# Feed-forward norm: the first groups' inverse roots ahead of the last group's logarithm, with two function loads repeated

**Profile.** The page is one execution under the profiler, slowest core; times in us unless marked ns, Lnnn a source line. Parts: engine busy times, 40 slices in busy tenths (PEclk is TensorE's granted clock), DMA queues, the critical chain, the costliest instruction groups (busy, mean ns, idle before and its releaser), DMA issues.

```text
span 526.9 us, 12230 instructions
## 1 busy us (share of the span) xinstructions
PE 453.6 (86%) x4284; PEld 365.1 (69%) x4284; DVE 348.3 (66%) x1105; ACT 356.0 (68%) x1007; POOL 267.3 (51%) x249
## 2 busy tenths in 40 slices
PE   6687889988997699999984998996899999994973
PEld 3456778886776588888863776775688888863752
DVE  2666445548899777777643555998677777635474
ACT  2334434342996888878878475996888788877664
POOL 6652430001343666666651565980866666542791
PEclk9989999997998999999998798997999999997996
DMA  8442400000232322223382000333122222210002
GB/s 256 138 99 43 82 1 0 1 2 0 109 130 86 128 82 83 82 83 89 87 184 46 0 1 33 128 120 111 42 83 81 83 81 83 83 41 0 0 2 80
DMA packets 42185, 37.71 MB, mean 72 GB/s; under 512 B 21986, under 2 KB 28428, under 8 KB 42124
## 3 DMA queue, kind: packets, MB, share of 16 engines
q1 hardware_dynamic: 42124, 36.92, 23.8%
HBM read 27.47 MB, written 9.44 MB: 70 GB/s over the span
## 4 chain that ended last, share of the span: by engine, by line
PE 40%; DVE 31%; ACT 9%; issue 5%; POOL 5%; DVEq 0%; POOLq 0%; ACTq 0%
DVE big L1197 8%; PE ps L682 6%; PE ps L714 6%; PE ps L552 4%; DVE ss L1152 3%; DVE qk_all L1140 3%; DVE ss L1146 3%; PE ps L693 3%; PE ps L770 3%; PE ps L772 3%; PE ps L771 3%; DVE nmax L1037 3%; DVE ot L1209 3%; PE ps L572 2%; ACT big L903 2%
## 5 line engine op out<-in xcount | busy, mean ns | idle before, releaser
L903 ACT ACTIVATE big<-big,smax 128x128 f32<-128x128 f32 x256 | 99.3, 391 | 21.0 <-DVE smax L1197 21.0
L430 POOL TENSOR_TENSOR big<-qk_all,scaled 128x1024 f32<-128x1024 f32 x32 | 77.0, 2406 | 53.9 <-DVE big L1174 23.6
L453 POOL TENSOR_TENSOR big<-big,sinv 128x1024 f32<-128x1024 f32 x32 | 60.7, 1897 | 38.0 <-DVE sinv L1203 38.0
L659 PE MATMUL ps<-ident,big 128*128 128x128 f32 x256 | 64.9, 293 | 8.2 <-DVE big L1174 2.5
L1197 DVE CUSTOM_DVE_ANT_0 big<-ps,mask,qinv 128x128 f32<-128x128 f32 x240 | 67.7, 347 | 4.2 <-PE ps L682 1.1
L659 PEld LDWEIGHTS ps<-ident,big 128*128 128x128 f32 x256 | 37.2, 145 | 16.8 <-issue 10.5
L903 ACT ACTIVATION_READ_ACCUMULATOR big<-big,smax 128x1 f32 x256 | 48.3, 189 | 0.0
L417 POOL CAST hs_hi<-x 128x128 fp32r<-128x128 f32 x16 | 4.6, 290 | 75.2 <-DVE x L1080 54.9
L572 PE MATMUL ps<-qk_all,big 128*128 128x128 f32 x272 | 37.6, 283 | 5.2 <-DVE big L231 2.7
L693 PE MATMUL ps<-ident,big 128*128 128x128 f32 x256 | 38.9, 274 | 3.5 <-POOL big L453 1.8
L845 ACT ACTIVATE big<-ps,bias 128x129 f32<-128x129 f32 (+15 forms) x16 | 18.7, 1168 | 34.4 <-DVE bias L1040 34.4
(11 more groups left out here) (162 smaller groups left out, 1251.1 us busy)
## 6 DMA issues: line engine op xcount, KB each, us to landing
v_dram<-v_tmp SPq DMA_DIRECT2D x32, 256.0 KB, 2.0
vs<-v_dram SPq DMA_DIRECT2D x32, 256.0 KB, 2.8
vm<-v_dram SPq DMA_DIRECT2D x62, 128.0 KB, 3.1
scaled<-in_xpos SPq DMA_DIRECT2D x8, 512.0 KB, 6.5
qk_all<-in_rope SPq DMA_DIRECT2D x4, 512.0 KB, 8.9
wqkv<-in_w_qkv SPq DMA_DIRECT2D x2, 768.0 KB, 4.2
big<-in_x SPq DMA_DIRECT2D x4, 256.0 KB, 8.2
out<-qk_all SPq DMA_DIRECT2D x4, 256.0 KB, 2.3
```

The costliest lines, as they stand in the source:

```text
L430: g.tensor_tensor(tc[u].rearrange("p (s h) d -> p s h d", s=2), qk_all[:, t].rearrange("p (s h) d -> p s h d", s=2), scaled[:, 0, :, t:t + ...
L453: g.tensor_tensor(pr.rearrange("p (b k) -> p b k", b=8), sc[u].rearrange("p (b k) -> p b k", b=8), sinv[:, :, None].to_broadcast([P, 8, P] ...
L659: mm(ps[:, bank, P * g:P * (g + 1)], cos[:, c:c + P], ident[:], is_transpose=True, start=True, stop=False)
L903: act_fn(sc[u][:, P * c:P * (c + 1)], sc[u][:, P * c:P * (c + 1)], ACT.Exp, scale=-1.0, bias=smax[:, u, c:c + 1], accum_out=ssum[:, c:c + ...
```

**Starting point.**

| what | value |
|---|---|
| time, median of 3 (lowest to highest) | 529.58 us (528.02 to 530.99) |
| the profiled execution's own time | 528.71 us |
| its span | 526.9 us |
| mean granted TensorE clock | 0.952 |
| busy: TensorE, VectorE, ScalarE, GpSimd | 453.6, 348.3, 356.0, 267.3 us |
| first up-projection matmul, layer 0 and layer 1 | 290.35 and 484.07 us |
| second group's first up-projection matmul | 297.12 and 489.67 us |
| step of an up-projection matmul of 512 columns in the chain, first 12 of layer 0, then later | 0.43 us, then 0.23 us |

**Task.**

```python
x = x + o @ wo                       # end of local attention
h = shift_token(x)
mu = h.mean(-1, keepdims=True)
var = h.var(-1, keepdims=True)
h = (h - mu) / jnp.sqrt(var + 1e-05) * lg + lb
h = h @ w1 + b1
a, g = jnp.split(h, 2, axis=-1)
h = a * jax.nn.gelu(g, approximate=False)
x = x + h @ w2 + b2
```

**Modification.** The centred copies of the norm move from ScalarE to VectorE (each behind its square). After three logarithms ScalarE loads Exp, makes the first three inverse roots with the last two squares and the first high part between them, loads Ln again for the last two logarithms, loads Exp again for the last root, and then loads Gelu. The first group's low part moves from GpSimd to VectorE. TensorE takes the variance of part 0 one step sooner, ahead of the centring of part 2, those of parts 1 and 2 sooner too, and waits for the last two logarithms only ahead of the third chunk of the first group.

```diff
@@ -486,7 +486,6 @@
                     pool.wait_ge(s_fl, 2)
                     g.tensor_tensor(fin[64:128, a:N], x0[64:128, a + 1:N + 1], xb[64:128, a + 1:N + 1], ALU.add).then_inc(s_fl, 1)
                     pool.wait_ge(s_fl, 3)
-                hn_low(0)
                 hn_low(1)
                 for j in range(GROUPS):
                     if l == DEPTH - 1 and j == GROUPS - 1:
@@ -747,16 +746,16 @@
                         pe.wait_ge(s_exp, 8 * TILES * (l + 1))
                         centred(1)
                     if t == TILES + 1:
-                        variance(0)
                         variance(1)
+                        variance(2)
                     if t >= 2:
                         project_out(t - 2, T - 2, T + 2 if ahead else TILES * (l + 1))
                     if 1 <= t <= TILES:
                         transpose_probs(t - 1, T - 1, 1)
                     if t == TILES + 1:
-                        variance(2)
                         centred(3)
                     if t == TILES:
+                        variance(0)
                         centred(2)
                 each_tile(-1, TILES + 2, step)
                 centred(4)
@@ -764,7 +763,7 @@
                 variance(4)
 
 
-                pe.wait_ge(s_ln, len(FFN_NORM_PARTS) * (l + 1))
+                pe.wait_ge(s_ln, len(FFN_NORM_PARTS) * l + 3)
                 def one_pass(o, w, x, start, stop):
 
                     mm(o, w[0], x[0], start=start, stop=False)
@@ -776,6 +775,8 @@
                     h = (hn_hi[:, part], hn_lo[:, part])
                     pe.wait_ge(s_nlo, J + 1)
                     for c, (o, m) in enumerate(CHUNKS):
+                        if j == 0 and c == 2:
+                            pe.wait_ge(s_ln, len(FFN_NORM_PARTS) * (l + 1))
                         after(pe, s_gu, 3 * (J - 1) + c + 1)
                         for bank, f, semaphore in ((2 * c, HID + o, s_g), (2 * c + 1, o, s_a)):
                             one_pass(ps[0:m, bank, :], (w1_hi[:, f:f + m], w1_lo[:, f:f + m]), h, True, True).then_inc(semaphore, 1)
@@ -909,11 +910,10 @@
                     act_fn(pt2[:, 512 * b:512 * (b + 1)], ps[:, 4, :], ACT.Copy).then_inc(s_pte, 1)
 
 
-                def save_centred(n):
+                def square_centred(n):
                     _, a, b = FFN_NORM_PARTS[n]
                     act.wait_ge(s_cp, len(FFN_NORM_PARTS) * l + n + 1)
                     act_fn(sqf[:, P * a:P * b], norm_part(n), ACT.Square).then_inc(s_sqf, 1)
-                    act_fn(hc[:, P * a:P * b], norm_part(n), ACT.Copy).then_inc(s_hc, 1)
 
                 def variance_log(n):
                     _, a, b = FFN_NORM_PARTS[n]
@@ -930,7 +930,7 @@
                     if t == -1:
                         nc.scalar.preload_act_table(ACT.Exp)
                     if t == TILES:
-                        save_centred(0)
+                        square_centred(0)
                     if t >= 1:
                         save_pt(t - 1, T - 1, 0)
                     if 0 <= t < TILES:
@@ -940,8 +940,8 @@
                     if t == TILES - 1:
                         nc.scalar.preload_act_table(ACT.Ln)
                     if t == TILES:
-                        save_centred(1)
-                        save_centred(2)
+                        square_centred(1)
+                        square_centred(2)
                 each_tile(-1, TILES + 1, step)
 
                 def hn_high(j):
@@ -965,17 +965,25 @@
                     act_fn(y_out[:, 4 * j:4 * j + 4, :].rearrange("p t d -> p (t d)"), ps[:, 7, :], ACT.Copy).then_inc(s_fcopy, 1)
 
 
-                for j in range(3):
-                    variance_log(j)
-                save_centred(3)
-                save_centred(4)
-                variance_log(3)
-                variance_log(4)
-                for j in range(GROUPS):
+                def inverse_root(j):
                     part = slice(GROUP * j, GROUP * (j + 1))
                     act.wait_ge(s_ln, len(FFN_NORM_PARTS) * l + (j + 1 if j < 3 else 5))
                     act_fn(rs[:, part], rs[:, part], ACT.Exp, scale=-0.5).then_inc(s_rs, 1)
+
+                for j in range(3):
+                    variance_log(j)
+                nc.scalar.preload_act_table(ACT.Exp)
+                inverse_root(0)
+                square_centred(3)
+                square_centred(4)
+                inverse_root(1)
                 hn_high(0)
+                inverse_root(2)
+                nc.scalar.preload_act_table(ACT.Ln)
+                variance_log(3)
+                variance_log(4)
+                nc.scalar.preload_act_table(ACT.Exp)
+                inverse_root(3)
                 nc.scalar.preload_act_table(ACT.Gelu)
                 for j in range(GROUPS):
                     J = GROUPS * l + j
@@ -1214,14 +1222,25 @@
                         c = bass.ds(P * t + h, P)
                         v.tensor_tensor(xb[a:b, c], ps[a:b, 0, 0:P], src[a:b, c], ALU.add).then_inc(s_xb, 1)
 
+                def save_centred(n):
+                    _, a, b = FFN_NORM_PARTS[n]
+                    dve.wait_ge(s_sqf, len(FFN_NORM_PARTS) * l + n + 1)
+                    v.tensor_copy(hc[:, P * a:P * b], norm_part(n)).then_inc(s_hc, 1)
+
                 def step(t, u):
                     T = TILES * l + t
+                    if t == TILES + 1:
+                        save_centred(1)
+                        save_centred(2)
                     if t < TILES:
                         maximum(t, T, u)
                     if t + 2 < TILES:
                         times_sin(t + 2, T + 2, u, 0)
                     if t >= 2:
                         save_out(t - 2, T - 2, u)
+                    if t == TILES:
+                        save_centred(0)
+                    if t >= 2:
                         residual(t - 2, T - 2)
                     if t + 2 < TILES:
                         times_sin(t + 2, T + 2, u, 1)
@@ -1230,15 +1249,35 @@
                 each_tile(0, TILES + 2, step)
 
 
+                save_centred(3)
+                save_centred(4)
                 dve.wait_ge(s_wrest, 16 * 28)
-                for j in range(GROUPS):
-                    J = GROUPS * l + j
+
+                def times_rstd(j):
                     part = slice(GROUP * j, GROUP * (j + 1))
                     dve.wait_ge(s_hc, len(FFN_NORM_PARTS) * l + (j + 1 if j < 3 else 5))
-                    dve.wait_ge(s_rs, J + 1)
+                    dve.wait_ge(s_rs, GROUPS * l + j + 1)
                     v.tensor_tensor(hn[:, part], hc[:, part], rs[:, part], ALU.mult).then_inc(s_hr, 1)
-                    dve.wait_ge(s_hr, J + 1)
+
+                def scale_shift(j):
+                    part = slice(GROUP * j, GROUP * (j + 1))
+                    dve.wait_ge(s_hr, GROUPS * l + j + 1)
                     v.tensor_scalar(hn[:, part], hn[:, part], cols[:, l, 0:1], cols[:, l, 1:2], ALU.mult, ALU.add).then_inc(s_hn, 1)
+
+                def first_low():
+                    part = slice(0, GROUP)
+                    dve.wait_ge(s_nhi, GROUPS * l + 1)
+                    v.tensor_tensor(hn_lo[:, part], hn[:, part], hn_hi[:, part].bitcast(F), ALU.subtract).then_inc(s_nlo, 1)
+
+                times_rstd(0)
+                scale_shift(0)
+                times_rstd(1)
+                first_low()
+                scale_shift(1)
+                for j in range(2, GROUPS):
+                    times_rstd(j)
+                    scale_shift(j)
+
                 def gate(J, c):
                     m, part = CHUNKS[c][1], slice(GROUP * c, GROUP * (c + 1))
                     dve.wait_ge(s_a, 3 * J + c + 1)
```

**Predicted.** It took TensorE's 6.45 us idle behind ScalarE's chain, between attention and feed-forward in each layer, as the bound; 3 us kept in layer 0 plus 1 us in layer 1 gave 4 us: 525.5 us, range 522.5 to 528.5.

**After the run.** New time over old: 0.9932, so faster.

With the change the kernel took 526.09 us (median of 4 runs, 524.84 to 526.95) against 530.29 us before in the same session (528.02 to 531.03). The ratio is 0.9932, with a 95% interval of 0.9907 to 0.9957: about 3.6 us faster (the two medians alone lie 4.2 us apart).

A forecast was written before the change was run, and what follows sets the result against it.

The forecast's parts named there:

- The sum: Both layers' step from attention to feed-forward: 3 us kept in layer 0 plus 1 us in layer 1, 4 us together.
- The first matmul 3.5 us sooner: Layer 0's first up-projection matmul: near 286.8 instead of 290.35, from a first product 2.6 us sooner and a low part 0.85 sooner.
- The copies end at 284.0: VectorE's copies of the last two centred parts end there; the first product then starts, instead of at 286.62.
- The low part on VectorE, 0.85 us: First group's low part takes 0.7 us on VectorE instead of 1.55 on GpSimd, so the first matmul gains 0.85.
- The first Gelu no sooner, at 292.3: Layer 0, ScalarE: added roots, loads and logarithms, some 6.4 us behind the first high part, keep the Gelu as before (292.01).
- the second group at 293.8: Layer 0's second up-projection, before at 297.1, starts near 293.8 once the first gate is through; 3 us kept.
- GpSimd holds layer 1, so 1 us is kept: Layer 1: GpSimd's low parts hold the third group; its first gated low part comes only about 1 us sooner.
- The way to the other side: TensorE, waiting for Gelu, runs second group at 0.43 instead of 0.23 us per matmul; time 531 us; slower given 0.07.

**Why the prediction was right.**

In this part the times inside a layer are counted from the start of the norm's first centring matmul. In layer 0's profiles that matmul starts at 271.53 us before and 273.09 us after, so a time of the changed kernel less 1.56 us compares with a time that was forecast.

**The sum.** It said that 3 us are kept in layer 0 and 1 us in layer 1, together 4, and forecast 525.5 us; measured were 526.09 us and a ratio of 0.9932 (3.6 us). In the traces, from the norm's first centring matmul to the end of the feed-forward stage, layer 0 became 2.84 us shorter and layer 1 0.92 us.

**The main cause** is ScalarE's order: load, roots and first high part no longer wait for the last two logarithms. With this order alone, TensorE's wait for those logarithms moved to fit, and the copies, the low part and the order of the variances as before, the kernel took 525.30 us against 529.25, ratio 0.992, and the two stages lost 4.13 us; the whole change took 3.76 off them. With the order put back and all else kept, 1.76 us remained (528.22 us against 529.25).

**The first matmul 3.5 us sooner, behind VectorE's copies.** Right: 3.47 us in both layers. The wait for the copies is also what the change gave away: with the last two copies moved behind the first product, the second group started at 21.55 us instead of 22.62, and the stages fell by 2.79 us more. The prediction saw the wait but did not price it as a loss.

**The copies end at 284.0, because the moved variance costs 0.8 us on TensorE.** The figure came out (284.04 us), but by luck; the reason was another. The last residual addition of the attention did come 0.86 us later, but the copies did not wait for TensorE. They waited for the squares, and these stood on ScalarE behind the Exp load and the first root, which began as soon as the third logarithm was through. That logarithm ended 0.89 us sooner than before (9.40 us instead of 10.29), as the variance of part 2 now went ahead of the attention's output projection. The prediction left out both, the place of the squares behind load and root and the sooner logarithm. With the logarithm as late as before, the same chain would have ended the copies some 0.9 us later, at about 284.9 (an estimate from these rows), so the two cancel. The sooner logarithm also nearly cancels the 1.07 us by which the copies hold back the first high part, so the second group starts at 22.62 with the whole change and at 22.50 with the order alone.

**The low part on VectorE, 0.85 us.** Right for the first matmul, which starts 0.91 us later with the low part back on GpSimd. The sum rightly gave it nothing further on: there the two stages took 108.61 us against 108.68.

**The first Gelu no sooner, at 292.3; the second group at 293.8, when the first gate is through.** Right: 294.03 less 1.56 is 292.47, and the second group came at 294.15 on the same scale. ScalarE's chain of loads, logarithms and roots sets it. But TensorE did not run far ahead and wait, as the prediction put it: its first group, which began at 0.43 us a matmul, ended only 0.28 us before. With the two repeated loads left out (and an addition of the same shape for the last logarithms) the second group of layer 0 gained just 0.45 us of the 2.72 on ScalarE, the two stages 2.6 us together, and the time came to 522.18 us against 529.25. So the repeated loads are not free, and most of their price falls in layer 1.

On such a load the Trainium skill ("ScalarE: Activation LUTs", section "What ACT_TABLE_LOAD costs") gives about 1283 ns for the load plus about 1380 ns of drain, 2.66 us per switch. The load agrees (1.28 us in every row here). The drain is not seen: in the changed kernel each repeated load starts 0.02 us behind the operation ahead of it and the next operation 0.01 us behind the load, and two loads fewer brought ScalarE 2.72 us. By the Trainium skill's figure two switches would be about 5.3 us, an estimate.

**GpSimd holds layer 1, so 1 us is kept.** Right for the changed kernel: GpSimd's first gated low part came 0.73 us sooner, the third group's low part 0.77, and the third group waited 0.51 us for it. It was not so in the kernel before, as the prediction read it: there that low part was ready 0.42 us before TensorE came to the third group. So the third group gained 1.19 us where the second had gained 1.92, and the stage 0.92.

**The way to the other side, TensorE at half clock in the second group.** It did not come: the second group ran at 0.23 to 0.24 us a matmul in the chain. The first group again began at 0.43, which cost nothing in layer 0's second group, since ScalarE was later still: with the two loads left out TensorE was ready for it 0.45 us sooner at the same 0.43.

**What to carry to other kernels.**

When one late part holds a chain of function loads on ScalarE, finish what is ready first and pay the loads again, as long as the next engine has work for about as long as the repeated chain lasts (here about 7 us of first-group matmuls over 6.5 us on ScalarE). An operation moved to another engine is worth what it does to the wait that ends last: look where it stands in its new queue, for a copy that waits for late data blocks all that is behind it. Count a local change from a fixed event in its own stage, not from the start of the span.

**What the runs showed of the hardware.**

Part of the 2.79 us that the kernel with the last copies behind the first product saved in its stages does not show in its time. In its profile a stretch of layer 1's attention, some 50 us into that layer, ran at the lower of TensorE's two levels. Stretches of that kernel (length; busy us of PE, its weight loads, DVE, ACT and POOL; then the granted clock, DMA share and GB/s):

```profile
362.00:368.00 6.00, 3.66 (x74) 3.04 (x64) 3.98 (x22) 4.87 (x19) 2.17 (x1) 0.98 0.47 148
368.00:377.00 9.00, 7.56 (x57) 6.55 (x58) 3.71 (x17) 5.45 (x20) 6.40 (x4) 0.50 0.00 1
```

The same stretches of the changed kernel, which began layer 1 2.53 us later (320.93 against 318.40):

```profile
362.00:368.00 6.00, 3.00 (x48) 2.62 (x48) 4.80 (x23) 5.14 (x15) 0.15 (x1) 1.00 0.64 173
368.00:377.00 9.00, 6.37 (x100) 5.32 (x102) 5.80 (x30) 7.68 (x32) 8.32 (x4) 1.00 0.02 6
```

A granted 0.50 is 1.2 GHz, 1.00 is 2.4 GHz. Just before, TensorE was partly idle in both, 3.66 and 3.00 busy of 6 us, yet only one fell. With the changed kernel's stretches taken 2.53 us later, so that they hold the same work, it is the same: 3.16 busy of 6 us, and 1.00 in both. From the first projection of layer 1 to its first centring the one took 147.22 us, the other 143.13. The run times fall into groups with the span's mean granted clock: this kernel took 521.5 to 522.1 us in the three runs with 0.967, 523.2 and 523.3 at 0.965 and 0.960, and 525.9 to 529.0 in the five with 0.948 to 0.955. The kernel with the copies back on ScalarE, also at 0.50 from 368 to 377 us in its profile, took 522.56 and 523.01 us at 0.959 and 526.7 to 528.4 in eight runs at 0.951. Whether the sooner end of the first stage has to do with it was not tried; what decides the level stays open.
